# Ten tables looked up and 16 gathered, and a ring of ten groups for the gathered rows

## The chip, the cores and the metric

The kernel runs on one core of one Trainium2 chip. The time is the device time of one launch in microseconds (us). TensorE (PE) multiplies, VectorE (DVE) and ScalarE (ACT) work element by element, GpSimd (POOL) issues the gathers, and SyncE (SP) issues most other transfers.

## What is computed

The kernel is the upper part of a recommendation model, for a batch of 2048 rows, all in float32:

```
e = stack([tbl_f[ids[:, f]] for f in range(26)])         # 26 tables of 128 columns
combined = concatenate([dense, e], axis=1)               # 27 features x 128
inter = einsum('bfd,bgd->bfg', combined, combined)       # products of all pairs
z = concatenate([dense, inter[upper triangle], dense])   # 128 + 351 + 128 = 607
h = relu(z @ W_top1 + b_top1)                            # 512
h = relu(h @ W_top2 + b_top2)                            # 256
y = h @ W_top3                                           # 1
```

The smallest tables have 1000 rows each, the others 1250, 12500 or 125000.

## The kernel before

The batch goes in eight chunks (0 to 7) of 256 rows, each of two tiles (h = 0, 1) of 128 rows. XT holds a chunk's 27 features with the 128 columns on the partitions. A feature comes there in one of two ways.

**Lookup.** Eleven tables of 1000 rows (LOOKUPS) stay in SBUF, each as 125 partitions x 8 rows, split into a high and a low part. VectorE makes a table of zeros and ones from the indices (`one_hot`, eight instructions of L490, in two halves, two buffers). TensorE multiplies it with the table: 8 x 2 matmuls of L587 in `look_up`. ScalarE copies the result from PSUM to XT (`lookup_out`, L344).

**Gather.** For the other 15 tables GpSimd issues one indirect DMA for each table and tile (L321), 30 a chunk, into X. TensorE transposes them in groups of up to four (`transpose_group`, L596), ScalarE copies a group to XT (`transpose_out`, L351). With 15 tables a tile has groups of 4, 4, 4 and 3. X has one buffer for each tile, so a group's place is filled again when its transposes of the chunk before are done.

A *fill* is one lookup or one group. The order of the fills is written by hand: `TRANSPOSES_AFTER` puts one group behind each of the lookups 2 to 9, and lookup 10 stands alone at the end. The fills take three PSUM banks in turn. The lookups 0 and 1 of the next chunk are made early, between the last products (AHEAD). Then TensorE does the pair products of the chunk (`products`, L609, 512 small matmuls in eight pieces), interleaved with layer 1 of the chunk before (`layer1`, L624 and L629), layer 2 (L642, L647) and the result (L654). The products go through DRAM (Z, `pack`) and come back in the layout XP, which VectorE splits into XPR (`pair_parts`, L515 and L517).

In chunk 0 the tables are loaded and split one after the other: ScalarE makes the high part (`table_hi`), VectorE the low part (`table_lo`) behind each one-hot. In chunk 1 the weights are split: `weights_hi` on ScalarE (L339), `weights_lo` on VectorE (L501). All parts share one buffer, wraw, so each load waits for the split ahead; W2 is the last (load L295). TensorE waits for all four before layer 1 of chunk 0 (`w_lo`, 4). Nothing else sets the order: each engine runs its own list, and semaphores make it wait.

## Time and profile before

| | |
|---|---|
| median of 3 runs | 395.89 us (394.88 to 396.26) |
| the profiled execution | 396.22 us |
| its span, first to last instruction | 394.4 us |
| TensorE busy | 351.7 us, 89% |
| VectorE busy | 262.2 us, 66% |
| GpSimd busy | 237.0 us, 60% |
| ScalarE busy | 177.8 us, 45% |
| mean granted TensorE clock | 0.973 |

All times are of one profiled execution. A share is an average over stages with different limits: what a stage is bound by is read from the waits in it. "L587" is line 587 of the kernel before. "Granted clock" 1.00 is 2.4 GHz, 0.50 is 1.2 GHz. "Issue" behind an arrow means that nothing the profile shows released the engine. Matmul ends are modelled, and some records of matmuls can be missing.

### The profile page before, as it was taken

How to read it: one execution, taken by the hardware profiler on the slowest of the kernel's cores; microseconds unless marked ns; L12 is line 12 of the kernel's file. 1: busy time of each engine (PE TensorE's matmuls, PEld its weight loads, DVE VectorE, ACT ScalarE, POOL GpSimd, SP SyncE). 2: the span in 40 equal slices, each digit the busy share in tenths (PEclk: the TensorE clock that was granted, in tenths of full speed). 3: DMA queues.
4: the chain of work that ended last, by engine and by line, in shares of the span. 5: the costliest groups of instructions: out<-in, count | busy, mean ns of one | idle time of the engine just before them, and what ended most of it. 6: DMA issues, size and time to landing. Idle time of an engine off the chain costs nothing.

```text
span 394.4 us, 14594 instructions
## 1 busy us (share of the span) xinstructions
PE 351.7 (89%) x6363; PEld 324.8 (82%) x6363; DVE 262.2 (66%) x792; ACT 177.8 (45%) x303; POOL 237.0 (60%) x251
## 2 busy tenths in 40 slices
PE   3776659977999999999999999999999999999546
PEld 2675648976889988999889988999899988998444
DVE  5999935987359953898179944995389817951021
ACT  5755412643435453554344543644355434454304
POOL 5777777777776777477747775577747773000020
PEclk9999988989999999999999999999999999999959
DMA  7876631662216422442235321542244223200310
GB/s 195 225 194 179 193 107 52 212 180 82 70 57 203 122 72 70 167 124 84 72 132 143 100 71 50 192 115 73 72 169 126 86 69 126 78 2 3 136 37 0
DMA packets 35611, 43.80 MB, mean 111 GB/s; under 512 B 16710, under 2 KB 27737, under 8 KB 35548
## 3 DMA queue, kind: packets, MB, share of 16 engines
q1 hardware_dynamic: 23692, 26.04, 20.9%
q0 software_dynamic: 7808, 15.87, 14.9%
q10 hardware_dynamic: 4048, 0.97, 1.1%
q8 instruction: 50, 0.82, 0.8%
q14 instruction: 13, 0.11, 0.1%
HBM read 32.32 MB, written 10.53 MB: 109 GB/s over the span
## 4 chain that ended last, share of the span: by engine, by line
PE 76%; POOL 7%; DMA 6%; issue 5%; ACT 3%; SPq 2%; DVE 1%; DVEq 0%; ACTq 0%
PE Fps L587 36%; PE Gps L609 14%; PE Lps L629 8%; POOL X L321 7%; PE Fps L596 5%; PE Mps L642 4%; PE Lps L624 4%; SPq L227 2%; DMA Z<-late 2%; PE Mps L647 2%; PE Mps L654 2%; DMA wraw<-in_w_pairs_dram 1%; DMA X<-in_tbl_dram,idx 1%; DMA late<-Z 1%; PE Fps L629 1%
## 5 line engine op out<-in xcount | busy, mean ns | idle before, releaser
L321 POOL DMA_INDIRECT X<-in_tbl_dram,idx x240 | 233.7, 974 | 94.2 <-issue 71.3
L490 DVE TENSOR_SCALAR onehot<-lidx,rows 125x256 fp32r<-125x256 f16 x704 | 215.6, 380 | 60.0 <-PE Fps L587 58.1
L587 PE MATMUL Fps<-onehot,tbl 125*128 125x256 f32 x1408 | 194.7, 292 | 14.4 <-ACT XT L351 7.0
L587 PEld LDWEIGHTS Fps<-onehot,tbl 125*128 125x128 f32 x1408 | 177.8, 195 | 20.8 <-ACT XT L351 8.3
L344 ACT ACTIVATE XT<-Fps 128x256 f32<-128x256 f32 x88 | 59.1, 711 | 71.2 <-PE Fps L587 71.2
L609 PE MATMUL Gps<-XT 128*32 128x27 f32 x4096 | 58.2, 197 | 7.5 <-issue 5.4
L609 PEld LDWEIGHTS Gps<-XT 128*32 128x32 f32 x4096 | 47.6, 111 | 19.1 <-issue 8.1
L629 PE MATMUL Lps<-XPR,W 117*128 117x256 f32 x270 | 38.5, 288 | 9.3 <-DVE XPR L564 9.3
L351 ACT ACTIVATE XT<-Fps 128x512 f32<-128x512 f32 x64 | 46.1, 720 | 0.5 <-PE Fps L596 0.5
L366 ACT ACTIVATE late<-Gps 128x432 f32<-128x432 f32 x32 | 30.3, 948 | 34.7 <-PE Gps L609 32.9
L629 PEld LDWEIGHTS Lps<-XPR,W 117*128 117x128 f32 x270 | 35.5, 195 | 9.5 <-DVE XPR L564 9.5
L521 DVE TENSOR_TENSOR H1R<-late,H1R 128x256 fp32r<-128x256 f32 x32 | 13.5, 422 | 41.7 <-ACT late L378 41.7
L596 PE MATMUL Fps<-ident,X 128*128 128x128 f32 x240 | 37.2, 274 | 2.6 <-ACT XT L344 1.3
L372 ACT ACTIVATE H1R<-Lps,small 128x256 fp32r<-128x256 f32 x30 | 14.3, 475 | 47.3 <-PE Lps L629 47.3
L596 PEld LDWEIGHTS Fps<-ident,X 128*128 128x128 f32 x240 | 27.7, 140 | 4.2 <-issue 3.4
L227 POOL DMA_DIRECT2D late<-Z x4 | 2.5, 642 | 46.4 <-DMA Z<-late 46.4
L385 ACT ACTIVATE late<-Mps,small 128x256 f32<-128x256 f32 x16 | 6.7, 470 | 30.7 <-PE Mps L647 30.7
L642 PE MATMUL Mps<-H1R,W 128*128 128x256 f32 x128 | 20.1, 296 | 0.4 <-ACT H1R L372 0.4
L624 PE MATMUL Lps<-XD,W1D 128*128 128x256 f32 x90 | 17.7, 307 | 2.5 <-DVE XPR L517 2.5
L642 PEld LDWEIGHTS Mps<-H1R,W 128*128 128x128 f32 x128 | 16.4, 189 | 2.0 <-ACT H1R L372 1.1
L335 ACT ACTIVATE tbl<-late 125x1024 fp32r<-125x1024 f32 x11 | 11.7, 1063 | 8.9 <-DMA late<-in_lookup_tables_dram 8.9
L624 PEld LDWEIGHTS Lps<-XD,W1D 128*128 128x128 f32 x90 | 12.5, 188 | 3.5 <-issue 2.7
(47 smaller groups left out, 115.0 us busy)
## 6 DMA issues: line engine op xcount, KB each, us to landing
Z<-late SPq DMA_DIRECT2D x8, 864.0 KB, 4.0
late<-in_lookup_tables_dram SPq DMA_DIRECT2D x11, 448.0 KB
X<-in_tbl_dram,idx POOLq DMA_INDIRECT x240
Z<-late SPq DMA_DIRECT2D x8, 416.0 KB
lidx<-ids_dram SPq DMA_DIRECT2D x7, 384.0 KB
lidx<-ids_dram SPq DMA_DIRECT2D x7, 320.0 KB, 3.8
late<-Z SPq DMA_DIRECT2D x60, 29.2 KB
D<-in_dense_dram SPq DMA_DIRECT2D x8, 128.0 KB
```

The lines of the kernel that those rows point to most:

```text
L321: pool.indirect_dma_start(X[h][:, s, :], None, a[f"tbl_{GATHERED[s]}"], bass.IndirectOffsetOnAxis(idx[:, c * TILES + h, s:s + 1], 0)).then ...
L344: act.activation(features[:, :, u], Fps[:, fill_bank(fill), 0:CHUNK], ACT.Copy).then_inc(features_out, 1)
L351: act.activation(features[:, h * P:(h + 1) * P, slot:slot + n], Fps[:, fill_bank((h, t)), 0:n * P].rearrange("d (f b) -> d b f", f=n), ACT ...
L366: act.activation(E[:, :, r * QR:(r + 1) * QR].rearrange("p g m -> p m g"), Gps[:, r % GBANKS, 0:QR * F].rearrange("p (m g) -> p m g", m=QR ...
L372: act.activation(H1R[:, 0, n, :], layer1_bank(c, n), ACT.Relu, bias=b1[:, n:n + 1]).then_inc(h1_hi, 1)
L490: last = dve.tensor_scalar(onehot[u % ONEHOTS][:, k, :], lidx[0:VP, u, :], rows[:, k:k + 1], None, ALU.is_equal)
L587: last = pe.matmul(Fps[:, fill_bank(fill), 0:CHUNK], tbl[:, u, part, k, :], onehot[u % ONEHOTS][:, k, :], start=(k == 0 and part == 0), st ...
L596: last = pe.transpose(Fps[:, fill_bank((h, t)), n * P:(n + 1) * P], X[h][:, s, :], ident[:, :])
L609: last = pe.matmul(Gps[QUAD * q:QUAD * (q + 1), r % GBANKS, m * F:(m + 1) * F], XT[:, b * F:b * F + QUAD], XT[:, b * F:(b + 1) * F], start ...
L624: pe.matmul(layer1_bank(c, n), W1D[:, wp, n * P:(n + 1) * P], XD[:, xp, :], start=(wp == xp), stop=False)
L629: last = pe.matmul(layer1_bank(c, n), W1[:, wp, i, n * P:(n + 1) * P], XPR[:, xp, i, :], start=False, stop=(i == KT - 1 and xp == 1))
L642: pe.matmul(Mps[:, m * CHUNK:(m + 1) * CHUNK], W2[:, part, k, cols], H1R[:, 0, k, :], start=(k == 0 and part == 0), stop=False)
```

## The change

Table 19 goes from the lookups to the gathers, so ten tables are looked up and 16 gathered. Each tile then has four groups of four. X becomes one ring of ten groups of four features; group i, counted over all chunks and tiles, takes place i % 10 and waits for the transposes of group i - 10. Each place has a semaphore of its own. The indices of the later chunks, which are loaded into the end of X, now lie in the places 6 to 9, so the wait for their copy stands ahead of group 6. In chunk 1 the split of W2 moves: on ScalarE from behind lookup 9 to behind lookup 8, on VectorE from behind one-hot 10 to behind one-hot 9.

```diff
-LOOKUPS = [0, 1, 3, 4, 6, 9, 10, 13, 15, 16, 19]
+LOOKUPS = [0, 1, 3, 4, 6, 9, 10, 13, 15, 16]
...
+XGROUPS = 10
...
-        X = [sbuf(f"X{h}", [P, NG, D]) for h in range(TILES)]
+        X = sbuf("X", [P, XGROUPS, 4, D])
...
-        later_ids32 = X[1][0:U, :, :].rearrange("p s d -> p (s d)")[:, 0:LATER].bitcast(i32)
+        FIRST_GROUPS = XGROUPS - 4
+        later_ids32 = X[0:U, FIRST_GROUPS:, :, :].rearrange("p g s d -> p (g s d)")[:, 0:LATER].bitcast(i32)
...
+        def group_index(c, h, t):
+            return (c * TILES + h) * NT + t
...
             for c in range(CHUNKS):
                 for h in range(TILES):
-                    if c == 0 and h == 1:
-                        pool.wait_ge(later_ids_ready, 1)
                     for t in range(NT):
-                        if c:
-                            pool.wait_ge(transposed, transposed_by(c - 1, h, t))
-                        for s in TGROUPS[t]:
+                        i = group_index(c, h, t)
+                        if i == FIRST_GROUPS:
+                            pool.wait_ge(later_ids_ready, 1)
+
+                        if i >= XGROUPS:
+                            pool.wait_ge(transposed, i - XGROUPS + 1)
+                        for n, s in enumerate(TGROUPS[t]):
                             pool.indirect_dma_start(
-                                X[h][:, s, :], None, a[f"tbl_{GATHERED[s]}"],
+                                X[:, i % XGROUPS, n, :], None, a[f"tbl_{GATHERED[s]}"],
                                 bass.IndirectOffsetOnAxis(idx[:, c * TILES + h, s:s + 1], 0)
-                            ).then_inc(x_landed[h][t], 16)
+                            ).then_inc(x_landed[i % XGROUPS], 16)
...
-                    if c == 1 and u == 9:
+                    if c == 1 and u == 8:
                         weights_hi(3, W2[:, 0, :, :], wraw[:, :].rearrange("p (k n) -> p k n", k=NB1))
...
-                    if c == 1 and u == 10:
+                    if c == 1 and u == 9:
                         weights_lo(3, W2[:, 1, :, :], wraw[:, :].rearrange("p (k n) -> p k n", k=NB1),
                                    W2[:, 0, :, :])
...
             def transpose_group(c, h, t):
-                pe.wait_ge(x_landed[h][t], 16 * len(TGROUPS[t]) * (c + 1))
+                i = group_index(c, h, t)
+                pe.wait_ge(x_landed[i % XGROUPS], 16 * 4 * (i // XGROUPS + 1))
                 wait_for_bank(c, (h, t))
```

TensorE's list at the end of chunk 0, before: L587 is a lookup, L596 a group of transposes, L609 the pair products (the first six of their eight pieces).

```order
L596 MATMUL Fps<-ident,X 128x128 x4
L587 MATMUL Fps<-onehot,tbl 128x256 x16
L596 MATMUL Fps<-ident,X 128x128 x3
L587 MATMUL Fps<-onehot,tbl 128x256 x16
L609 MATMUL Gps<-XT 32x27 x192
```

The same place now, where L595 is the lookup, L605 the transposes and L618 the products:

```order
L595 MATMUL Fps<-onehot,tbl 128x256 x16
L605 MATMUL Fps<-ident,X 128x128 x4
L595 MATMUL Fps<-onehot,tbl 128x256 x16
L605 MATMUL Fps<-ident,X 128x128 x4
L618 MATMUL Gps<-XT 32x27 x192
```

A lookup stood between the last transposes and the products; now the products follow the transposes themselves. The same holds for the end of the lookups of every chunk.

ScalarE's list in chunk 1, before, from the split of the third part of W1 (first L339) to that of W2 (second L339); L344 copies a lookup, L351 a group:

```order
L339 ACTIVATE W<-wraw 117x512
L344 ACTIVATE XT<-Fps 128x256
L351 ACTIVATE XT<-Fps 128x128x4
L344 ACTIVATE XT<-Fps 128x256
L351 ACTIVATE XT<-Fps 128x128x4
L344 ACTIVATE XT<-Fps 128x256
L351 ACTIVATE XT<-Fps 128x128x3
L339 ACTIVATE W<-wraw 128x1024
L344 ACTIVATE XT<-Fps 128x256
```

And now (L347 the splits, L352 and L359 the copies, L380 the first copy of layer 1):

```order
L347 ACTIVATE W<-wraw 117x512
L352 ACTIVATE XT<-Fps 128x256
L359 ACTIVATE XT<-Fps 128x128x4
L352 ACTIVATE XT<-Fps 128x256
L359 ACTIVATE XT<-Fps 128x128x4
L347 ACTIVATE W<-wraw 128x1024
L352 ACTIVATE XT<-Fps 128x256
L359 ACTIVATE XT<-Fps 128x128x4
L380 ACTIVATE H1R<-Lps,small 128x256
```

The split of W2 stood behind the copies of lookups 7, 8 and 9 with their groups; now it stands behind those of 7 and 8.

## Rows read from the trace of the kernel before

**Rows 1.** The page: engines' busy us, instruction queue, chain that ended last.

```profile
PE 351.7 (89%) x6363; PEld 324.8 (82%) x6363; DVE 262.2 (66%) x792; ACT 177.8 (45%) x303; POOL 237.0 (60%) x251
...
q8 instruction: 50, 0.82, 0.8%
...
PE 76%; POOL 7%; DMA 6%; issue 5%; ACT 3%; SPq 2%; DVE 1%; DVEq 0%; ACTq 0%
```

**Rows 2.** Chain of waits in order of time: start us, us, what.

```profile
154.03 2.10 PE Fps L587 x16
...
325.29 2.11 PE Fps L587 x16
```

**Rows 3.** Timeline, chunk 7: start us, us, engine line op names [idle before <-releaser].

```profile
345.47 2.16 PE L587 MATMUL Fps<-onehot,tbl 125*128 125x256 f32 x16
...
347.82 2.16 PE L587 MATMUL Fps<-onehot,tbl 125*128 125x256 f32 x16
...
350.07 2.16 PE L587 MATMUL Fps<-onehot,tbl 125*128 125x256 f32 x16
...
352.06 0.51 PE L624 MATMUL Lps<-XD,W1D 128*128 128x256 f32 x3
```

**Rows 4.** Gathers: ns min/median/max, first/last start; idle before them until: us, times.

```profile
L321 POOL DMA_INDIRECT X<-in_tbl_dram,idx x240: 938/944/1720, 3.5 to 328.5; - x120
...
  PE Fps L596: 21.0, 5
```

**Rows 5.** Timeline of GpSimd.

```profile
3.50 1.17 POOL L321 DMA_INDIRECT X<-in_tbl_dram,idx  x1 [1.93 <-DMA idx<-in_gather_ids_dram]
...
40.74 0.94 POOL L321 DMA_INDIRECT X<-in_tbl_dram,idx  x1 [0.30 <-issue]
...
43.24 0.94 POOL L321 DMA_INDIRECT X<-in_tbl_dram,idx  x1 [0.30 <-issue]
...
119.97 1.14 POOL L321 DMA_INDIRECT X<-in_tbl_dram,idx  x1 [1.77 <-PE Fps L596]
```

**Rows 6.** Timeline of VectorE, chunk 2.

```profile
120.82 14.94 DVE L490 TENSOR_SCALAR onehot<-lidx,rows 125x256 fp32r<-125x256 f16 x48 [0.51 <-PE Fps L587]
```

**Rows 7.** Timeline of TensorE, end of chunk 0.

```profile
42.10 2.14 PE L587 MATMUL Fps<-onehot,tbl 125*128 125x256 f32 x16 [1.15 <-ACT XT L351]
44.87 0.55 PE L596 MATMUL Fps<-ident,X 128*128 128x128 f32 x3 [0.63 <-DMA X<-in_tbl_dram,idx]
45.84 2.14 PE L587 MATMUL Fps<-onehot,tbl 125*128 125x256 f32 x16 [0.42 <-issue]
48.75 3.81 PE L609 MATMUL Gps<-XT 128*32 128x27 f32 x251 [0.77 <-ACT XT L344]
56.01 2.16 PE L609 MATMUL Gps<-XT 128*32 128x27 f32 x128 [3.46 <-issue]
59.46 0.32 PE L609 MATMUL Gps<-XT 128*32 128x27 f32 x5 [1.30 <-issue]
```

**Rows 8.** Timeline, end of chunk 1's lookups.

```profile
85.10 0.35 SPq L295 DMA_DIRECT2D wraw<-in_w_dram  x1
...
85.72 0.73 ACT L351 ACTIVATE XT<-Fps 128x512 f32<-128x512 f32 x1
...
90.94 1.04 ACT L339 ACTIVATE W<-wraw 128x1024 fp32r<-128x1024 f32 x1
...
94.84 0.59 PE L624 MATMUL Lps<-XD,W1D 128*128 128x256 f32 x3 [2.53 <-DVE XPR L517]
```

**Rows 9.** DMA issues by line: size, us from issue to landing.

```profile
wraw<-in_w_dram SPq DMA_DIRECT2D x1, 512.0 KB, 3.6
```

**Rows 10.** Products by stretch: us, PE busy, PEld busy, PEclk, DMA, GB/s.

```profile
139.00:155.00 16.00, 6.76 (x448) 5.36 (x448) 1.00 0.22 62
352.00:369.00 17.00, 6.41 (x512) 5.50 (x512) 1.00 0.02 4
```

**Rows 11.** Stretch: us; PE, PEld, DVE, ACT, POOL busy; PEclk, DMA, GB/s.

```profile
56.00:59.70 3.70, 2.39 (x133) 2.21 (x132) 0.00 (x0) 0.93 (x1) 2.79 (x4) 0.50 0.20 58
```

More of the change, by code:

```diff
@@ L49 @@
 FBANKS = 3
-assert NF == U + TILES * NT
+SPREADS = (U + 1) // 2
+assert NF == U + TILES * NT and NG == 4 * NT
 AHEAD = 2
@@ L162, in dlrm_tower @@
         xd_ready = sem("xd_ready")
-        x_landed = [[sem(f"x_landed{h}_{t}") for t in range(NT)] for h in range(TILES)]
+        x_landed = [sem(f"x_landed{i}") for i in range(XGROUPS)]
         onehot_ready = sem("onehot_ready")
@@ L417, in _ @@
             table_hi(1)
-            for o in range(FBANKS, 6):
+            for o in range(FBANKS, SPREADS):
                 indices_out(o)
@@ L592, in transpose_group @@
             def transpose_group(c, h, t):
-                pe.wait_ge(x_landed[h][t], 16 * len(TGROUPS[t]) * (c + 1))
+                i = group_index(c, h, t)
+                pe.wait_ge(x_landed[i % XGROUPS], 16 * 4 * (i // XGROUPS + 1))
                 wait_for_bank(c, (h, t))
                 for n, s in enumerate(TGROUPS[t]):
-                    last = pe.transpose(Fps[:, fill_bank((h, t)), n * P:(n + 1) * P], X[h][:, s, :], ident[:, :])
+                    last = pe.transpose(Fps[:, fill_bank((h, t)), n * P:(n + 1) * P], X[:, i % XGROUPS, n, :], ident[:, :])
                 last.then_inc(transposed, 1)
@@ L665, in spread_first_indices @@
                 pe.wait_ge(first_ids_ready, 1)
-                for o in range(6):
+                for o in range(SPREADS):
                     us, place = spread_place(o)
```

## The prediction, made before the changed kernel was run

> **What bounds the kernel now.** I read the page first. TensorE is busy 89% of the span and makes up 76% of the chain that ended last, so it is the engine to follow [rows 1]. The chain in order of time then shows a beat: the first lookup of a chunk starts at 154.03 and the same one four chunks later at 325.29, so a chunk lasts (325.29 - 154.03) / 4 = 42.82 us, and the pieces between are TensorE's own [rows 2]. The timeline of a late chunk gives the price of each step: a lookup with four transposes behind it repeats every 347.82 - 345.47 = 2.35 us, one with three transposes every 350.07 - 347.82 = 2.25, and the last lookup, with nothing behind it, holds TensorE for 352.06 - 350.07 = 1.99 [rows 3].
>
> Two other engines come near the beat. GpSimd issues 240 gathers of 0.94 us; it begins at 3.50 and never pauses until the 91st, at 119.97, which had waited 1.77 us for a transpose. So its pitch is (118.20 - 3.50) / 90 = 1.274 us per gather. That is the first of five such waits, 21.0 us in all, so the other four are 4.8 each [rows 4, 5]. VectorE makes six one-hot tables in one stretch of 14.94, 2.49 each, against TensorE's 2.35 [rows 6].
>
> The start is different. In chunk 0 TensorE waits for the last gathers: the 30th gather starts at 40.74, its data release the transposes at 44.87, 4.13 us later, and one more lookup follows (45.84) before the pair products start at 48.75 [rows 5, 7]. Those products then stand still twice on "issue" [rows 7]. In chunk 1 the gate is the weights: TensorE waits until 94.84 for VectorE's split of XPR, which follows the split of W2 on ScalarE (90.94) and VectorE (92.00) [rows 8].
>
> **Chunks 2 to 7.** One lookup goes, one group per tile grows from three transposes to four. The group behind lookup 9 becomes the last: from its lookup to the next matmul before is 2.25 + 1.99 = 4.24, and 2.35 now, so 1.89 is saved. The other three-transpose group costs 2.35 - 2.25 = 0.10 more. Net 1.79 a chunk, on TensorE's own chain, six times: 10.7 us. The dropped one-hot table and the dropped copy to XT lay beside TensorE and save nothing of their own. What is late next is VectorE's XPR split: with tables up to lookup 9 it is one table (2.49) earlier against TensorE's 2.24 earlier arrival, so its margin does not shrink. VectorE loses 0.14 per table against the beat, and now has one table fewer in which to lose it.
>
> **Gathers.** 32 instead of 30 in a chunk: 32 x 1.274 = 40.8 us against a new beat of 42.82 - 1.79 = 41.0. Before, 30 x 1.274 = 38.2 against 42.8. So GpSimd fits by 0.2 us a chunk, and only because the ring lets it run without a pause. Does it? Counting eight groups a chunk from 0, group i waits until group i - 10 is transposed. Group 18 (chunk 2) starts with the 73rd gather at 3.5 + 72 x 1.274 = 95.2 and needs group 8, the first of chunk 1; all of chunk 1's groups are copied before 90.94, where W2's split stands behind them [rows 8]. Two thirds of a chunk of lead stay, as both go at nearly one beat: no wait. With two fixed halves, group 16 would have waited for group 8 and lost what rows 4 show. The data: the last gather starts at 3.5 + 255 x 1.274 = 328.4 and lands by 332.5; TensorE took it before at 347.82 + 1.99 = 349.8 [rows 3] and will want it 1.0 + 2.2 + 5 x 1.79 + 0.1 - 0.4 = 11.9 earlier by the terms below, at 338. Slack 5.5 us at the end; in chunk 1 it is (90.94 - 1.4) - (3.5 + 63 x 1.274 + 4.13) = 1.6. GpSimd's lost pause costs a little: a group of 64 products takes 6.76 / 7 = 0.97 us while gathers run and 6.41 / 8 = 0.80 when they are over [rows 10]. One group of eight lay in the pause, at most 0.17 x 5 chunks = 0.8, at least nothing, if the difference has another cause; I take 0.4.
>
> The Trainium skill has a rule against this change. Rows first: the gathers keep a median of 944 ns, minimum 938 [rows 4], while VectorE's one-hots run without a gap [rows 6]. "SBUF — State Buffer", section "SBUF: two separate sides", says that GpSimd and a VectorE operation that takes both ports exclude each other for whole instructions and that GpSimd's descriptors starve meanwhile. If that held for the one-hots, each gather would stretch toward the next VectorE gap and the fourth rival below would come true (409 against my 382.6); the median speaks against it, the maximum of 1720 ns [rows 4] says that something does stretch single gathers.
>
> **Chunk 0.** VectorE and ScalarE prepare one table less, 45.84 - 42.10 = 3.74 us of the pitch [rows 7], but two more gathers take 2.5: the 32nd starts at 43.24 [rows 5]. With the same 4.13 it releases the last transposes at 47.37; three transposes take 0.55, so four some 0.7, and the products start 0.77 behind the last fill, for its copy [rows 7]: 48.8, against 48.75. The 3.74 is thus lost wholly to the gathers: zero. The landing could be shorter, as the index loads that fill the queues then are issued earlier: the gather's own 0.94 is the lower bound, products then 3.2 us earlier.
>
> By "DMA: Bandwidth & Descriptors", section "Anatomy of one DMA", of the Trainium skill, such a transfer has a fixed part near 2.0 us; an estimate from that page, 2.15 for 64 KB, would start the products 2.0 us earlier than my zero. The trace shows 4.13 in a crowded queue.
>
> Then the stalls. 251 products run, TensorE stops for 3.46, 128 more run, it stops for 1.30 [rows 7]. The instruction queue carried 50 packets for 6363 matmuls and as many weight loads, 255 instructions each [rows 1], so 128 pairs are one packet, and the stops are TensorE waiting for its program; it resumes at 56.01 and 59.46, 3.45 apart, for 2.16 of work. From 56.00 on the granted clock is 0.50, its lower level of 1.2 GHz, after 3.46 of standing still [rows 11]. The change takes 16 - 2 = 14 pairs out ahead of the products, so the seams move to products 265 and 393: the second lies inside the first lookup of chunk 1 now. Against that TensorE stands longer before the products (44.25 to 47.37), so the clock may drop there already, which costs a lookup of 2.16 up to as much again if it lasts into chunk 1. Bounds: one stall gone, -3.5; one more of 3.45, +3.5. I take -1.0, on the side of one seam leaving the products.
>
> "Runtime: NRT & Kernel Launch", section "Instruction fetch mechanics", of the Trainium skill calls the crossing of such a block mostly hidden; here 3.46 us are open [rows 7]. By the page the move of the seams would be worth nothing, and my sum 1.0 higher.
>
> **Chunk 1.** W2's load is issued at 85.10, 3.6 to landing: 88.7 [rows 8, 9]. Before, its split stood on ScalarE behind the copies of lookup 9, and began at 90.94, 94.84 - 90.94 = 3.90 ahead of the layer. Now it stands behind lookup 8's copies (they end at 85.72 + 0.73 = 86.45), so it starts at the landing, and the layer at 88.7 + 3.9 = 92.6: -2.2. Bounds: 0 if the landing slips to 90.9; the same -2.2 is also the most, since nothing before 85.10 moves.
>
> **Sum.** -1.0 - 2.2 - 10.7 + 0.4 = -13.5. The profiled execution took 396.22 (span 394.42): 382.7. Its time is 0.33 over the median of 395.89, inside the spread shown, so I name 382.6.
>
> **Rivals.**
> 1. Start-up gives nothing (15%): the clock falls before the products and a seam lands badly (+1.5), W2 lands late (0). 395.9 - 10.3 + 1.5 = 387.1. For it: the longer stand before the products. Against: 88.7 is a measured landing.
> 2. Start-up gives more (12%): last gather lands in about 2 us and one stall goes, 3 us more than summed: 379.6.
> 3. GpSimd becomes the bound (8%): from a pitch of (338 - 7.63) / 255 = 1.296 on, 1.7% over today's. At 1.31 the last group is there at 341.7, 3.7 late: 386.3. Against: the first 90 gathers, under full load, kept 1.274.
> 4. Slower than before (4%): gathers, now without pause, collide with VectorE's instructions. The tail behind the last transposes is 394.4 - 349.8 - 1.89 = 42.7, so before's time is passed when the last group arrives after 351.7, a pitch over 1.349. At 1.40, 409.
> 5. The ring does not free GpSimd: then "POOL X <- PE" stays; at today's 4.7 a chunk its beat would be 45.5, 3 us over TensorE's. Under 1%, as i - 10 is always long done.
>
> **How the numbers follow.** Forecast 60%, its own range 381 to 385. The rivals take it from 379.6 to 387.1; the range is 379.6 to 387.6. A change of over 0.3%, 1.2 us, is what can be told from none. Faster holds the forecast and rivals 1, 2 and 3: 94%. Same 2%, slower 4%.
>
> **What would show it.** Beat between first lookups 41.1. GpSimd's waits for transposes gone, its last gather near 328. Products of chunk 0 at 48.8, seams at 265 and 393. W2's split on ScalarE before lookup 9's copy, layer 1 of chunk 1 at 91.6 to 92.6. I am wrong if TensorE waits for X in chunks 2 to 7, if the beat stays above 41.6, or if the pitch passes 1.296.

## The result, and the profile after

| | before | changed |
|---|---|---|
| median, us | 395.38 (393.60 to 396.26, 4 runs) | 383.09 (380.42 to 385.92, 4 runs) |
| ratio, 95% interval | | 0.9675 (0.9633 to 0.9718) |
| profiled execution, us | 396.22, span 394.4 | 380.42, span 378.3 |
| median of a later repeat, us | 394.83 (393.28 to 399.43, 11 runs) | 383.13 (382.41 to 384.38, 6 runs) |

The change takes 12.3 us off the median. The execution that was profiled happens to be the fastest of its four: 15.8 us less than the one of before. The profile of the repeat was taken of its slowest execution, 384.38 (span 382.2), 11.8 less. Both are used below, because they bracket the forecast of 382.6.

The page of the changed kernel answers to [rows 1]: the engines' busy time and the chain that ended last.

```profile
PE 336.0 (89%) x6250; PEld 310.8 (82%) x6250; DVE 246.2 (65%) x727; ACT 173.3 (46%) x293; POOL 252.5 (67%) x267
...
PE 72%; POOL 8%; DMA 6%; issue 6%; ACT 5%; SPq 2%; DVE 1%; ACTq 0%; DVEq 0%
```

TensorE has 15.7 us less work and is still the engine to follow. GpSimd has 15.5 more, as much as TensorE lost, and has 8% of the chain, where it had 7%.

The gathers answer to [rows 4]: durations in ns with first and last start, what GpSimd waited for, and who waited for the data.

```profile
L329 POOL DMA_INDIRECT X<-in_tbl_dram,idx x256: 941/947/1859, 3.6 to 329.6; - x128
its engine sat idle before it (us, times) until:
...
  PE Fps L605: 0.6, 2
who waited for it (us, times):
...
  PE Fps L605: 6.7, 4
```

GpSimd's waits for TensorE fell from 21.0 us to 0.6. Its pitch is (329.6 - 3.6) / 255 = 1.278 us. The four waits of TensorE for gathered rows all lie in chunks 0 and 1.

The beat comes from the chain in order of time: first lookups of chunks 2, 4, 5 and 7 of the changed kernel, with two lookups between them (the fourth and the last of chunk 4). They answer to [rows 2].

```profile
106.93 2.10 PE Fps L595 x16
...
188.61 2.10 PE Fps L595 x16
...
197.52 1.99 PE Fps L595 x16
...
211.72 1.92 PE Fps L595 x16
...
229.45 2.10 PE Fps L595 x16
...
311.31 2.11 PE Fps L595 x16
```

The same view of the kernel before, chunk 2's first lookup and then four of the same places in chunk 4, to compare a chunk piece by piece:

```profile
110.77 2.11 PE Fps L587 x16
...
196.84 2.09 PE Fps L587 x16
...
205.51 1.98 PE Fps L587 x16
...
221.84 1.92 PE Fps L587 x16
...
239.69 2.11 PE Fps L587 x16
```

These rows split the gain of the profiled execution. The right column is the repeat's, read from its own chain in the same way, against the same execution of before.

| stretch | before, us | changed, us | difference | repeat's difference |
|---|---|---|---|---|
| start to chunk 2's first lookup | 110.77 | 106.93 | -3.84 | -2.73 |
| chunks 2 to 6 | 214.52 | 204.38 | -10.14 | -8.88 |
| chunk 7's first lookup to the end | 69.1 | 67.0 | -2.1 | -0.6 |
| span | 394.4 | 378.3 | -16.1 | -12.2 |

### Chunk 0

TensorE's timeline at the end of chunk 0 answers to [rows 7]:

```profile
46.05 0.66 PE L605 MATMUL Fps<-ident,X 128*128 128x128 f32 x4 [1.50 <-DMA X<-in_tbl_dram,idx]
47.46 1.89 PE L618 MATMUL Gps<-XT 128*32 128x27 f32 x139 [0.75 <-ACT XT L359]
50.98 1.78 PE L618 MATMUL Gps<-XT 128*32 128x27 f32 x128 [1.63 <-issue]
54.98 2.01 PE L618 MATMUL Gps<-XT 128*32 128x27 f32 x117 [2.22 <-issue]
56.92 3.54 PE L595 MATMUL Fps<-onehot,tbl 125*128 125x256 f32 x16
```

The gathers' row in the same timeline, GpSimd's last issue of chunk 0:

```profile
43.28 1.02 POOL L329 DMA_INDIRECT X<-in_tbl_dram,idx  x1 [0.30 <-issue]
```

The 32nd gather starts at 43.28 and releases the transposes at 46.05, 2.77 us later, where 4.13 was taken. The products start at 47.46 instead of 48.75. They stop twice, for 3.85 in all against 4.76. Chunk 1's first lookup starts at 56.92 against 59.72 in the same view of before: 2.8 earlier. It lasts 3.54 instead of the usual 2.10, at the clock's lower level, as the same lookup did before (3.45). The 2.77 is this execution's: in the other executions in which TensorE waits for it the same span is 2.55 to 3.74.

### Chunk 1

The timeline of the weights and of layer 1 in chunk 1 (L347 is ScalarE's split, L525 the split of XPR, L633 layer 1) answers to [rows 8]:

```profile
81.59 0.34 SPq L301 DMA_DIRECT2D wraw<-in_w_dram  x1
...
83.94 0.95 POOL L329 DMA_INDIRECT X<-in_tbl_dram,idx  x1 [0.30 <-issue]
...
85.17 1.06 ACT L347 ACTIVATE W<-wraw 128x1024 fp32r<-128x1024 f32 x1 [1.44 <-DMA wraw<-in_w_dram]
...
87.82 1.12 PE L605 MATMUL Fps<-ident,X 128*128 128x128 f32 x4 [2.54 <-DMA X<-in_tbl_dram,idx]
...
89.09 0.98 PE L633 MATMUL Lps<-XD,W1D 128*128 128x256 f32 x3 [0.16 <-DVE XPR L525]
```

W2 lands 85.17 - 81.59 = 3.58 us after its load is issued, and ScalarE takes it up at once. Layer 1 starts 3.92 later, at 89.09 against 94.84. That is 5.75 earlier. But the next chunk's first lookup is only 3.84 earlier: 1.9 is given back between the two. The windows of the stretch behind layer 1's start tell where. Columns: stretch, us, then busy us (instructions) of PE, PEld, DVE, ACT and POOL, the granted clock, DMA share, GB/s.

```profile
87.80:90.00 2.20, 2.02 (x8) 1.65 (x9) 2.17 (x6) 0.67 (x1) 1.66 (x2) 0.50 0.10 30
90.00:94.00 4.00, 4.00 (x78) 3.72 (x77) 2.49 (x9) 0.84 (x2) 3.01 (x4) 0.50 0.21 53
```

The granted clock is 0.50, the level of 1.2 GHz, while TensorE is busy nearly all the time. Ahead of it stands the wait of 2.54 for the gathers. The kernel before has such a stretch too, a little earlier (0.50 from 88 to 90, so that its lookup 9 lasts 3.54). The nine matmuls of L638 that follow last 2.12 us here and 1.24 in chunk 4.

### The profile page after: what moved, and what is told of

The parts are those of the page before. It is cut to its first block, busy times and chain, and to the rows that moved or that the text cites. A ratio compares the mean times of both kernels' runs of the same rounds, so it can differ in the third digit from the quotient of the medians.

```text
span 378.3 us, 14291 instructions
## 1 busy us (share of the span) xinstructions
PE 336.0 (89%) x6250; PEld 310.8 (82%) x6250; DVE 246.2 (65%) x727; ACT 173.3 (46%) x293; POOL 252.5 (67%) x267
## 4 chain that ended last, share of the span: by engine, by line
PE 72%; POOL 8%; DMA 6%; issue 6%; ACT 5%; SPq 2%; DVE 1%; ACTq 0%; DVEq 0%
PE Fps L595 30%; PE Gps L618 14%; PE Lps L638 9%; POOL X L329 8%; PE Fps L605 6%; PE Mps L651 5%; PE Lps L633 4%; SPq L233 2%; PE Mps L656 2%; PE Mps L663 2%; DMA Z<-late 2%; ACT XT L367 1%; DMA wraw<-in_w_pairs_dram 1%; DMA wraw<-in_w_dram 1%; ACT XT L352 1%
## 5 line engine op out<-in xcount | busy, mean ns | idle before, releaser
L329 POOL DMA_INDIRECT X<-in_tbl_dram,idx x256 | 249.2, 973 | 79.8 <-issue 77.1
L498 DVE TENSOR_SCALAR onehot<-lidx,rows 125x256 fp32r<-125x256 f16 x640 | 200.9, 387 | 55.1 <-PE Fps L595 53.4
L595 PE MATMUL Fps<-onehot,tbl 125*128 125x256 f32 x1280 | 176.4, 291 | 11.7 <-ACT XT L359 7.0
L595 PEld LDWEIGHTS Fps<-onehot,tbl 125*128 125x128 f32 x1280 | 161.1, 194 | 17.5 <-ACT XT L359 8.2
L352 ACT ACTIVATE XT<-Fps 128x256 f32<-128x256 f32 x80 | 53.4, 710 | 58.7 <-PE Fps L595 56.3
L618 PE MATMUL Gps<-XT 128*32 128x27 f32 x4096 | 55.5, 197 | 6.0 <-issue 4.7
L618 PEld LDWEIGHTS Gps<-XT 128*32 128x32 f32 x4096 | 46.7, 111 | 16.4 <-issue 6.5
L359 ACT ACTIVATE XT<-Fps 128x512 f32<-128x512 f32 x64 | 47.9, 748 | 5.8 <-PE Fps L605 5.8
L605 PE MATMUL Fps<-ident,X 128*128 128x128 f32 x256 | 39.4, 276 | 9.1 <-DMA X<-in_tbl_dram,idx 6.7
L638 PE MATMUL Lps<-XPR,W 117*128 117x256 f32 x270 | 39.3, 292 | 8.7 <-DVE XPR L572 8.7
L638 PEld LDWEIGHTS Lps<-XPR,W 117*128 117x128 f32 x270 | 36.4, 200 | 8.9 <-DVE XPR L572 8.9
L605 PEld LDWEIGHTS Fps<-ident,X 128*128 128x128 f32 x256 | 29.4, 141 | 11.1 <-DMA X<-in_tbl_dram,idx 7.5
L380 ACT ACTIVATE H1R<-Lps,small 128x256 fp32r<-128x256 f32 x30 | 14.3, 476 | 46.7 <-PE Lps L638 46.7
L633 PE MATMUL Lps<-XD,W1D 128*128 128x256 f32 x90 | 19.1, 324 | 0.2 <-DVE XPR L525 0.2
L633 PEld LDWEIGHTS Lps<-XD,W1D 128*128 128x128 f32 x90 | 13.1, 197 | 1.4 <-issue 0.5
```

Source lines behind the costliest of these rows:

```text
L329: pool.indirect_dma_start(X[:, i % XGROUPS, n, :], None, a[f"tbl_{GATHERED[s]}"], bass.IndirectOffsetOnAxis(idx[:, c * TILES + h, s:s + 1], 0)
L352: act.activation(features[:, :, u], Fps[:, fill_bank(fill), 0:CHUNK], ACT.Copy).then_inc(features_out, 1)
L359: act.activation(features[:, h * P:(h + 1) * P, slot:slot + n], Fps[:, fill_bank((h, t)), 0:n * P].rearrange("d (f b) -> d b f", f=n), ACT ...
L380: act.activation(H1R[:, 0, n, :], layer1_bank(c, n), ACT.Relu, bias=b1[:, n:n + 1]).then_inc(h1_hi, 1)
L498: last = dve.tensor_scalar(onehot[u % ONEHOTS][:, k, :], lidx[0:VP, u, :], rows[:, k:k + 1], None, ALU.is_equal)
L595: last = pe.matmul(Fps[:, fill_bank(fill), 0:CHUNK], tbl[:, u, part, k, :], onehot[u % ONEHOTS][:, k, :], start=(k == 0 and part == 0), st ...
```

## The experiments

Ratios are to the kernel before, run beside each kernel. The changed kernel itself has 0.9675 (0.9633 to 0.9718), and 0.9689 (0.9655 to 0.9724) in the repeat.

### The ring with eight places

```diff
-XGROUPS = 10
+XGROUPS = 8
```

> The changed kernel with the ring cut from ten places to eight, so group i waits for the transposes of group i - 8, as the two fixed halves of before would. Theory A (the ring is worth nothing here): with 32 gathers a chunk GpSimd is never more than one chunk ahead; in the trace of the changed kernel it starts the first group of chunk 2 near 3.6 + 64 x 1.273 = 85.1, and the transposes of group 8 are done by 67.3; so no wait, the beat stays at 40.9 and the time within 2 us of the changed kernel's 383.1 (381 to 385). Theory B (my prediction's words: two halves would have made group 16 wait and lost 4.7 us a chunk): beat 43 to 45, time 393 or more.

Measured: 382.28 (380.94 to 384.30, 6 runs), ratio 0.9649 (0.9601 to 0.9697). Beat (313.61 - 107.89) / 5 = 41.14. What GpSimd waited for in this kernel:

```profile
L329 POOL DMA_INDIRECT X<-in_tbl_dram,idx x256: 941/947/1966, 3.7 to 329.4; - x128
...
  PE Fps L605: 0.9, 3
```

Eight places for eight groups a chunk hold as much as two halves do, and nothing is lost. The two additional places of the ring are worth nothing that can be measured.

### The later split of W2

```diff
-                    if c == 1 and u == 8:
+                    if c == 1 and u == 9:
                         weights_hi(3, W2[:, 0, :, :], wraw[:, :].rearrange("p (k n) -> p k n", k=NB1))
```

> The changed kernel with the split of W2 on ScalarE put back behind the copies of lookup 9 and its group. Theory A (the split's place sets when layer 1 of chunk 0 starts): in the trace of the changed kernel the last copy ends at 89.6, so W2's split starts 4.5 us later than 85.17, and the layer 3.9 behind it, near 93.5 instead of 89.1; the time rises by 3 to 4.5, to about 387. Theory B (the gathers' landing at 87.8 sets it in any case): the layer starts within 1 us of before, the time stays at 383.

Measured: 386.50 (386.15 to 387.53, 4 runs), ratio 0.9757 (0.9700 to 0.9815). Timeline of this kernel, chunk 1:

```profile
88.04 1.04 ACT L347 ACTIVATE W<-wraw 128x1024 fp32r<-128x1024 f32 x1
...
91.95 0.98 PE L633 MATMUL Lps<-XD,W1D 128*128 128x256 f32 x3 [4.49 <-DVE XPR L525]
```

The split waits behind lookup 9's copy, which waits for the last gathers. Layer 1 starts 2.86 later than in the changed kernel and the median is 3.4 higher. Its lowest time, 386.15, is above the highest of all ten executions of the changed kernel, 385.92. The place of the split on ScalarE is a real part of the gain.

### The ring alone, in the kernel before

Nine places instead of ten, since ten do not fit into SBUF beside eleven tables; groups keep their sizes of four and three.

```diff
+XGROUPS = 9
...
-        X = [sbuf(f"X{h}", [P, NG, D]) for h in range(TILES)]
+        X = sbuf("X", [P, XGROUPS, 4, D])
...
-                        if c:
-                            pool.wait_ge(transposed, transposed_by(c - 1, h, t))
+                        if i >= XGROUPS:
+                            pool.wait_ge(transposed, i - XGROUPS + 1)
```

> The kernel before (11 tables looked up, 15 gathered) with the ring alone, of nine places, which is what fits beside eleven tables. Theory A: TensorE is the bound and GpSimd merely waits later; its waits of 21 us shrink or move, the beat stays 42.8, the time 395 to 396.5. Theory B: the deeper ring by itself gives something by removing GpSimd's pause: under 394.

Measured: 396.13 (393.40 to 397.93, 10 runs), ratio 1.0029 (0.9987 to 1.0070). GpSimd still waits, and its last gather still starts long before the end:

```profile
L331 POOL DMA_INDIRECT X<-in_tbl_dram,idx x240: 940/944/1907, 3.6 to 321.1; - x120
...
  PE Fps L607: 14.0, 6
```

No gain. A longer ring lets GpSimd run further ahead of TensorE, and nobody waits for that lead. The trace of this execution also tells how far two starts of the old order can differ: chunk 2's first lookup is at 107.69 here and at 110.77 in the profiled execution of before, and W2's split starts at 87.80 and not at 90.94, though its place is the same. From 86 to 90 the granted clock was 1.00 here and 0.59 there.

### The earlier split of W2 alone, in the kernel before

```diff
-                    if c == 1 and u == 9:
+                    if c == 1 and u == 8:
                         weights_hi(3, ...)
...
-                    if c == 1 and u == 10:
+                    if c == 1 and u == 9:
                         weights_lo(3, ...)
```

> The kernel before with only the split of W2 moved one lookup earlier on both engines (behind lookup 8 on ScalarE, behind one-hot 9 on VectorE). Theory A: W2 lands at 88.7, its split no longer waits for lookup 9's copy at 90.9, so layer 1 of chunk 0 could start 2.2 us earlier, but lookup 10 still holds TensorE until 92.3 and VectorE makes one-hot 10 behind W2's split, so it starts near 92.6 to 95; gain 0 to 2. Theory B: it is worth the whole 2.2 us of my sum: 393.2.

Measured: 397.82 (394.77 to 398.96, 10 runs), ratio 1.0032 (0.9997 to 1.0067). Timeline, chunk 1:

```profile
89.78 1.06 ACT L339 ACTIVATE W<-wraw 128x1024 fp32r<-128x1024 f32 x1 [2.24 <-DMA wraw<-in_w_dram]
...
92.01 2.52 DVE L490 TENSOR_SCALAR onehot<-lidx,rows 125x256 fp32r<-125x256 f16 x8
93.43 3.24 PE L587 MATMUL Fps<-onehot,tbl 125*128 125x256 f32 x16 [3.22 <-DVE onehot L490]
```

VectorE's part of the split follows at 90.87, after it had stood for 2.27. It waits with one-hot table 10 still to do, and TensorE's lookup 10 waits 3.22 for that table. In the changed kernel there is no table 10, so the move pays. This is the clearest interaction in the case: the edit is worth nothing that can be measured before the removed lookup, and its half on ScalarE alone is worth 3.4 us after it.

### More work for GpSimd

A memset of 128x128 on a scratch tile behind each group of four gathers.

```diff
+                        if i:
+                            pool.wait_ge(paced, i)
+                        pool.memset(scratch[:, :], 0.0).then_inc(paced, 1)
```

> The changed kernel with one memset of 128x128 on GpSimd behind each group of four gathers (0.20 us long in the trace of before, with its issue some 0.3 to 0.5), so that eight groups take 2.4 to 4 us longer. Theory A (at 32 gathers GpSimd's 40.8 us stand only just under TensorE's beat of 40.9): the beat is then GpSimd's, 43.1 to 44.8 us, TensorE waits for X in every chunk, the last gather starts near 346 to 360 and the time is 394 to 410. Theory B (GpSimd has room, as the ring lets it run ahead): the beat stays below 41.5, the time below 387.

Measured: 390.46 (389.66 to 391.95, 4 runs), ratio 0.9861 (0.9811 to 0.9911). The memset's group, the gathers and TensorE's wait for them in this kernel:

```profile
L337 POOL MEMSET scratch<- 128x128 f32 x64 | 16.0, 250 | 0.0
```

```profile
L331 POOL DMA_INDIRECT X<-in_tbl_dram,idx x256: 940/946/1941, 3.5 to 343.0; - x128
...
  PE Fps L610: 16.3, 11
```

The memset is cheap, 0.25 us, so the pitch rises to (343.0 - 3.5) / 255 = 1.331 and not as far as was expected. The time lies between the two ranges that were expected, 394 to 410 and under 387. TensorE now waits for gathered rows in 11 groups, 16.3 us in all. The prediction's arithmetic for rivals 3 and 4, that the last group arrives at 3.5 + 255 x pitch + 4.13 and that 42.7 us follow, gives 3.5 + 339.4 + 4.13 + 42.7 = 389.7, and 391.5 with the 1.8 around the span; 390.46 was measured. A rise of the pitch by 4% takes 7.4 of the 12.3 us back. The bound by GpSimd is real and near. It was not reached.

### The next chunk's lookup ahead of the last transposes

Lookup 0 of chunk 1 moves to between lookup 9 of chunk 0 and its transposes.

```diff
                 for u in range(AHEAD, U):
-                    feature_fills(c, u)
+                    look_up(c, u)
+                    if c == 0 and u == U - 1:
+                        look_up(1, 0)
+                    transpose_group(c, *TRANSPOSES_AFTER[u])
...
-                    feature_fills(1, 0)
```

> The changed kernel with lookup 0 of chunk 1 moved on TensorE into the wait for the last gathers of chunk 0 (behind lookup 9, ahead of its transposes); its copy to XT stays where it was. Theory A (chunk 0's end is bound by gathers, and TensorE's idle time there costs clock and time later): the lookup leaves the place behind the products, where it took 3.5 us at the lower clock; the products start at most 0.7 later; gain 1.5 to 3, 380 to 381.5. Theory B (the products stand still for their program in any case, and the weights' chain through DRAM sets chunk 1's end): the chain starts with the products' last copy, which moves by 3.5 - 0.7, so nothing less would be seen; if the time stays within 1 us of 382.7, the landing of chunk 1's last gathers at 87.8 holds the gain back.

Measured: 382.50 (380.50 to 383.78, 6 runs), ratio 0.9647 (0.9607 to 0.9687). TensorE's timeline:

```profile
48.12 3.83 PE L618 MATMUL Gps<-XT 128*32 128x27 f32 x250 [0.75 <-ACT XT L359]
...
87.08 0.66 PE L605 MATMUL Fps<-ident,X 128*128 128x128 f32 x4 [2.62 <-DMA X<-in_tbl_dram,idx]
```

And the window that showed 0.50 in the changed kernel, in the same columns:

```profile
90.00:94.00 4.00, 3.95 (x145) 3.54 (x139) 3.62 (x12) 1.81 (x5) 3.01 (x4) 1.00 0.20 53
```

The wait for the last gathers of chunk 0 goes. In chunk 1 TensorE waits 2.62 for its last gathers, as long as in the changed kernel, and yet the granted clock stays at 1.00. Layer 1 starts at 88.25 and chunk 2's first lookup at 104.92, 2.0 earlier than in the changed kernel. The median gains 0.6, inside the intervals: the five beats behind take 311.75 - 104.92 = 206.8 in this execution, where the changed kernel's took 204.4 and its repeat's 205.6.

### Where the stops of chunk 0 come from

Sixteen matmuls of 128 columns into an unused bank at the start. They were counted as 16 pairs in what was expected, but each shows as two records, so TensorE's program has 32 pairs more (6282 against 6250).

```diff
+            for _ in range(16):
+                pe.matmul(Mps[:, 0:P], ident[:, :], ident[:, :], start=True, stop=True)
```

> The changed kernel with 16 small matmuls (128 columns, into the unused bank Mps) added at the start, where TensorE idles from 5 to 8.6 us, so that 16 pairs of weight load and matmul more lie ahead of the products of chunk 0. Theory A (the stops in those products are seams of the program, 128 pairs apart): the stops move from behind products 139 and 267 back to behind 123 to 125 (where it may be hidden), 251 and 379. Theory B (the stops come from waits on data or from transfers in the way): they stay behind 139 and 267. The time: within 2 us of the changed kernel's either way.

Measured: 384.23 (383.71 to 388.73, 5 runs), ratio 0.9698 (0.9652 to 0.9744). TensorE's timeline:

```profile
48.78 3.68 PE L618 MATMUL Gps<-XT 128*32 128x27 f32 x235 [0.75 <-ACT XT L359]
55.76 2.20 PE L618 MATMUL Gps<-XT 128*32 128x27 f32 x128 [3.31 <-issue]
59.77 0.53 PE L618 MATMUL Gps<-XT 128*32 128x27 f32 x21 [1.80 <-issue]
```

The stops stood behind products 139 and 267. With 32 pairs more ahead of them they stand behind 235 and 363. A seam at 267 moves to 267 - 32 = 235, and the next one follows 128 later; the one at 139 moves to 107 and is seen no more as a stop. So the stops belong to places in the program that lie 128 pairs apart, not to the data. That the places are where a new packet of the program must have arrived is the prediction's reading of [rows 1], and fits; the trace does not show TensorE's fetches themselves.

### Work for TensorE in its wait of chunk 1

Twenty matmuls of 256 columns between lookup 9 of chunk 1 and its transposes.

```diff
+                    if c == 1 and u == U - 1:
+                        for _ in range(20):
+                            pe.matmul(Mps[:, 0:CHUNK], tbl[:, 0, 0, 0, :], tbl[:, 0, 0, 0:2, :], start=True, stop=True)
```

> The changed kernel with 20 matmuls of 256 columns on constant data (into Mps, unused then) between lookup 9 of chunk 1 and the wait for its last gathers, 2.2 us of work in an idle time of 2.5. Theory A (the granted clock of 0.50 from 87.7 to 94 comes from that idle time and costs some 3 us; before's 2.5 us of idle at 92.3 did not cost it): the clock stays at 1.00, chunk 2's first lookup comes 2 to 3 us earlier than 106.9, the time is 379.5 to 381. Theory B (the clock falls whatever fills the gap, or layer 1 is bound by VectorE): no change, 382.5 to 383.5.

Measured: 382.27 (380.01 to 383.22, 6 runs), ratio 0.9647 (0.9606 to 0.9688). The windows that showed 0.50 in the changed kernel:

```profile
87.80:90.00 2.20, 1.82 (x14) 1.61 (x15) 2.20 (x6) 0.68 (x1) 1.59 (x3) 1.00 0.10 30
90.00:94.00 4.00, 3.95 (x146) 3.41 (x144) 3.71 (x13) 1.68 (x4) 3.08 (x4) 1.00 0.22 59
```

The clock stays at 1.00, the level of 2.4 GHz, and TensorE does 146 matmuls in the four microseconds in which it did 78. Chunk 2's first lookup starts at 105.23 against 106.93, so a start at the upper level is worth about 1.7 us there. That the work in the gap is what kept the clock up is not shown: the kernel with the early lookup stood still for 2.62 in the same place and kept 1.00 too. In the medians it is 0.8 us, inside the intervals, as the five beats behind take 206.4 here.

### Both start-up edits together

The two edits above in one kernel.

```diff
+                    if c == 0 and u == U - 1:
+                        look_up(1, 0)
+                    if c == 1 and u == U - 1:
+                        for _ in range(20):
+                            pe.matmul(Mps[:, 0:CHUNK], tbl[:, 0, 0, 0, :], tbl[:, 0, 0, 0:2, :], start=True, stop=True)
```

> The changed kernel with both repairs of the start: lookup 0 of chunk 1 in the wait for chunk 0's last gathers, and 20 matmuls on constant data in the wait for chunk 1's. Theory A (the start is where the changed kernel still loses, and the two waits are apart): layer 1 of chunk 0 starts near 88.2, the clock is 1.00 from 88 on, and the time is 1 to 2 us under that of the changed kernel run beside it, some 381.5. Theory B (the landing of chunk 1's last gathers at 87 to 88 caps both, so the second adds nothing to the first): the same time as with either alone, 382.3 to 382.5, under 0.5 us apart from the changed kernel.

Measured: 381.87 (378.92 to 384.42, 6 runs), ratio 0.9658 (0.9609 to 0.9706). Chunk 2 starts at 104.77. It has the lowest median of the complete kernels, 1.3 under the repeat of the changed kernel beside it, but the intervals overlap. It beats the kernel before; that it beats the changed kernel is not established.

### No gathers in the later chunks

This kernel leaves out the gathers of chunks 4 to 7; TensorE transposes old rows there, without a wait, so the results of those chunks are not those of the model.

```diff
-            for c in range(CHUNKS):
+            for c in range(4):
...
-                pe.wait_ge(x_landed[i % XGROUPS], 16 * 4 * (i // XGROUPS + 1))
+                if c < 4:
+                    pe.wait_ge(x_landed[i % XGROUPS], 16 * 4 * (i // XGROUPS + 1))
```

> The changed kernel without the gathers of chunks 4 to 7 (TensorE transposes what the ring still holds, so the output of those chunks is wrong; everything else is unchanged). Theory A (running gathers slow the product matmuls, as groups of 64 took 0.97 us beside them and 0.80 without): from the end of the gathers near 165 us on each group takes 0.68 us from start to start and the beat falls from 40.8 to 41.9 down to 40.2 to 40.8, the time to some 380. Theory B (the groups' time comes from TensorE's own program supply and not from GpSimd): the groups keep 0.8 to 0.93 in chunks 4 to 6, the time stays at 383.

Measured: 380.45 (378.73 to 383.73, 4 runs), ratio 0.9628 (0.9565 to 0.9690). The products of seven groups in a late chunk of this kernel, in columns of windows with PE, PEld and ACT:

```profile
211.00:228.00 17.00, 5.42 (x448) 4.63 (x448) 2.80 (x3) 1.00 0.04 13
```

The same seven groups in the changed kernel (columns PE, PEld):

```profile
213.00:229.40 16.40, 6.12 (x448) 5.15 (x448) 1.00 0.29 75
```

What stands at the end of that stretch in the kernel without gathers, and its first and fourth lookup of chunk 4 from the chain:

```profile
227.82 0.27 PE L619 MATMUL Gps<-XT 128*32 128x27 f32 x8 [1.04 <-issue]
```

```profile
187.05 2.11 PE Fps L595 x16
...
195.67 2.04 PE Fps L595 x16
```

A group of 64 products takes 5.42 / 7 = 0.77 us without gathers and 6.12 / 7 = 0.87 beside them, and 6.76 / 7 = 0.97 before [rows 10]; in before's later chunks it is 0.91 to 0.94. So gathers do slow the products. But the beats of chunks 4 to 6 gain nothing by their absence: without gathers TensorE stands still for 1.04 behind the faster products, on "issue", and for 1.02 and 0.94 in the next two chunks. They are 41.03, 40.94 and 40.90, where the changed kernel has 40.84, 41.05 and 40.81. Chunk 3, whose products ran behind the last gather and had no such stop, has 40.22 against 40.83. The median is 2.7 us under the repeat's, but the executions overlap (378.73 to 383.73 against 382.41 to 384.38), and from chunk 4's first lookup to the end the profiled execution takes 192.5, not less than the 189.7 of the changed kernel. A gain of the whole by the missing gathers is not shown.

The gathers do show at the head of a chunk. From the first to the fourth lookup, chunk 4 takes 195.67 - 187.05 = 8.62 without gathers, 8.67 before, where GpSimd's pause lay in this stretch, and 8.91 in the changed kernel.

### The changed kernel once more

No edit.

> The changed kernel once more, unedited, on the chip of these runs, so that small differences can be read beside it. Theory A (the spread of 380.4 to 385.9 comes from the clock in the start and from the product groups): a median of 382 to 384, and a profile whose beat lies between 40.8 and 41.9. Theory B (the first four runs were lucky or unlucky as a set): a median outside 381.5 to 384.5.

Measured: 383.13 (382.41 to 384.38, 6 runs), ratio 0.9689 (0.9655 to 0.9724). TensorE's timeline of the profiled execution:

```profile
47.70 2.17 PE L618 MATMUL Gps<-XT 128*32 128x27 f32 x139 [0.75 <-ACT XT L359]
51.77 2.15 PE L618 MATMUL Gps<-XT 128*32 128x27 f32 x128 [1.90 <-issue]
...
88.36 0.94 PE L605 MATMUL Fps<-ident,X 128*128 128x128 f32 x4 [2.23 <-DMA X<-in_tbl_dram,idx]
```

The seams are at the same products, 139 and 267. Its mean granted clock is 0.960 against 0.972: its windows show 0.70 already in 46 to 50, and 0.50 from there to 60 and in 90 to 94. The first of its chunks with a full beat takes 41.96, the others 40.65 to 41.51. The two slowest, 41.96 and 41.51, each hold a stop of the products on "issue", of 0.76 and 0.73. So of the 4 us between two executions of one kernel 1.1 lie ahead of chunk 2, where the clock falls earlier, 1.3 in the beats of chunks 2 to 6 and 1.5 behind them.

## Why the prediction was right, and where it was not

**Chunks 2 to 7: the mechanism was right, the term too small in one execution.** Forecast 1.79 a chunk, 10.7 in all, less 0.4. The profiled execution shows 10.14 / 5 = 2.03 a chunk and 12.3 in all; the repeat 1.78 a chunk and 9.5 in all. The piecewise rows of chunk 4 say where a chunk's gain lies. From the first to the fourth lookup it lost 0.24 (8.67 before, 8.91 now). From the fourth to the last, one step less, it won 16.33 - 14.20 = 2.13. Behind the last lookup stand 17.85 before and 17.73 now, although four transposes (2.35 - 1.99 = 0.36) came into it. So the stretch of products and layers is 0.48 shorter, which the sum did not have. Why is open. The head is 0.24 longer, and that is what the sum had put into the next term.

**The +0.4 for GpSimd's lost pause: a real cost, and too small.** The sum laid it on the one group of products in the pause. In chunk 4 that group takes 0.76 before, in the pause, and 0.76 in the changed kernel, beside gathers. The cost shows just behind it, in the head of the chunk:

```profile
196.90 0.63 PE L605 MATMUL Fps<-ident,X 128*128 128x128 f32 x4 [0.34 <-ACT XT L352]
```

The first transposes of a chunk wait for ScalarE's copy of a lookup, by 0.32 to 0.63 in chunks 2 to 7 of the changed kernel. The trace of before shows no such wait in its chunks, nor do the chunks without gathers. The heads of chunks 3 to 7 are 8.91 to 9.20 where they were 8.67, 1.5 us in all, above the prediction's own bound of 0.8. The kernel before with the ring alone has both cases in one trace: GpSimd's pause lies in the head in chunks 5 and 6, which take 8.67, and there is none in that of chunk 3, which takes 8.93 (there the group of products is the slow piece, 0.96). The price of 0.17 was too low for the head, and it was worked out from the slowest stretch of products of before. Why the head is slower beside gathers is open.

**GpSimd fits by a hair: right.** Pitch 1.278 against the 1.274 of the forecast and the threshold of 1.296. TensorE waits for rows in chunks 0 and 1 only. The memset experiment moved the pitch over the threshold, and the time came out 1.0 from what the prediction's formula gives. So the bound of rival 3 is a true mechanism, and the arithmetic that rivals 3 and 4 share holds at 1.331. Rival 4's own cause, that gathers without pause stretch beside VectorE's instructions, did not come: the median went from 944 to 947 ns. The reason to give both little was sound: the first 90 gathers had run at full load with the same pitch. (Rival 5's "3 us over TensorE's" is against the old beat of 42.8; against its own new beat of 41.0 it is 4.5.) The rule of the Trainium skill against this change ("SBUF — State Buffer", section "SBUF: two separate sides") is not borne out here for the gathers: their median is 947 ns against 944 before, beside gap-free one-hot tables. It is the tables that take longer beside gathers, 2.52 against 2.19.

**"And only because the ring lets it run without a pause": wrong.** This sentence, with "with two fixed halves, group 16 would have waited for group 8 and lost what rows 4 show", is the step that failed. Eight places lost nothing, and the ring alone in the kernel before gained nothing. Group 16's first gather starts at 85.19 in the changed kernel and group 8's transposes end at 67.2, 18 us or over two fifths of a chunk ahead; the paragraph itself had counted two thirds for ten places. The pauses of [rows 4] came from GpSimd being 4.7 us a chunk faster than TensorE: an engine ahead must wait somewhere. With 32 gathers to a chunk of 40.9 us it is no longer ahead, and the waits vanish with any buffer. No term of the sum hung on the sentence, and therefore the number stood: by luck, as far as this step goes.

**Chunk 0: the term of -1.0 was too small; 2.8 and 2.3 were measured.** Two parts of it were off. The data of the last gather landed in 2.77 us and not 4.13, so the products started 1.3 earlier than the "48.8, against 48.75" that the sum had set to zero. The fixed part of near 2.0 us which the Trainium skill gives ("DMA: Bandwidth & Descriptors", section "Anatomy of one DMA"), stood nearer to the 2.77 than the row of before did; its estimate put the products 2.0 earlier, where 1.3 was measured. In the kernel with the added matmuls the same landing took 3.74. And the seams: forecast at 265 and 393, found at 139 and 267. That is the same comb, two pairs off (one of them is the index matmul of the table that went, 11 before and 10 now), but the prediction had moved the second out of the products and had not asked whether the one before it, at 137, now stops TensorE. It did. The stops cost 1.63 + 2.22 = 3.85 against 4.76, so no seam left the products, which the term had rested on. That the term was too small by nearly 2 us and not of the wrong sign is luck. The ring alone in the kernel before had stops of 2.02 and 1.84 at the old places, so their length varies by as much as the term, and the early split of W2 in the kernel before had 4.00 and 1.84. The crossing that the Trainium skill calls mostly hidden ("Runtime: NRT & Kernel Launch", section "Instruction fetch mechanics") is open here for 3.85 us.

**Chunk 1: the place of the split was right, what follows it was missed.** The landing of 3.6 and the 3.9 from split to layer came out as 3.58 and 3.92. But "the same -2.2 is also the most, since nothing before 85.10 moves" failed: the load itself came 3.5 earlier, at 81.59, as chunk 0 had ended 2.8 earlier. Layer 1 came at 89.09, not in 91.6 to 92.6. Then the gathers, which had been given a slack of 1.6, became late. They run at GpSimd's own pitch from the start and do not move when TensorE gets faster; the 64th starts at 83.94 and lands at 87.82, where 87.9 had been worked out. TensorE waits 2.54 for it, the clock falls to 0.50 in this execution and its repeat, and 1.9 of the 5.75 is given back. So chunk 2 starts 3.84 earlier in one execution and 2.73 in the other, against 3.2 forecast. The misses cancel, which is luck, and the total of the start-up is nearer than its parts. It must also be read with care: the row of 90.94 that the term was worked out from came behind a lookup at the clock's lower level. In the kernel with the ring alone the same split starts at 87.80, and chunk 2 at 107.69, only 0.8 behind the changed kernel. What is firm of the split is what the medians show, 3.4 us.

**The other rivals.** Rival 1 (nothing from the start-up) and rival 2 (3 us more than summed from it, by an early landing and one stall less) both missed: the early landing came, the missing stall did not. Rival 5 is excluded by the fallen waits, though for another reason than the ring.

**The total.** 382.6 against 383.09 and 383.13. The mechanism that carries most of it, the beat, is right. That the rest meets to half a microsecond is not: the terms that were too small, the head of the chunk and the fall of the clock have about the same size, and executions of one kernel differ by 4 us and more.

**What stays open.** Why a group of products takes 0.87 in one execution and 0.97 in another at the same clock. In the kernel with the later split seven groups of chunk 3 took 6.76, as in the kernel before. Eight groups at 0.10 would be 0.8 a chunk, more than lies between a beat of 40.8 and one of 41.2. No run here separates its causes. The kernel without late gathers speaks for a part of TensorE's program supply: faster products there only led to a longer stop.

Open as well is where the start-up repairs go. The three kernels that have them reach chunk 2 at 104.77 to 105.23, 1.7 to 2.2 ahead of the changed kernel, and take 206.4 to 206.8 for the next five beats, where the changed kernel's two executions took 204.4 and 205.6. Open too is what makes the granted clock fall in chunk 1: it fell behind waits of 2.54 and 2.23 and not behind one of 2.62.

## What to carry over

Where two engines have nearly the same beat, work out the pitch at which the second takes over, and trust it when the trace already has a stretch of it at full load. A wait for a buffer on an engine that is ahead can tell of its lead and not of too small a buffer: ask who waits for that engine before giving it more room. A small move of a step can be worth nothing until another edit takes away the work between it and its use, so price such edits together, and check what else arrives at the new, earlier time.

## What the runs showed of the hardware

- TensorE stops at places of its program 128 matmul and load pairs apart in the products of chunk 0: 1.3 to 4.0 us each, and 32 pairs put ahead move the places by exactly 32. In later chunks the products' stops on "issue" are 0.2 to 0.8 beside gathers, and 0.94 to 1.04 in chunks 4 to 6 of the kernel without late gathers.
- A wait of 2.54 us in chunk 1 is followed by a granted clock of 0.50 up to 94.00, through dense work, and one of 2.23 in the repeat as well. A wait of 2.62 in the same place, in the kernel with the early lookup, is not, nor is one of 2.53 before layer 1 in the kernel before (1.00 from 94.84 to 99.00). So the length of the last wait alone does not decide it.
- Executions of the changed kernel spread from 380.4 to 385.9 us; the four of the first comparison fall in order of their mean granted clock, 0.972, 0.964, 0.960 and 0.956 for 380.42, 382.85, 383.32 and 385.92. The order is no rule: of the kernel with matmuls in the wait the fastest, 380.01, has 0.968 and the slowest, 383.22, has 0.978.
- VectorE's one-hot tables are slower beside gathers: most took 2.50 to 2.59 us with them in the changed kernel and 2.19 in the chunks without, while the gather's median never left 944 to 947 ns.
